# Local attention layers: three steps a unit, shifts on TensorE, 64-query blocks, powers on GpSimd

### Which function is being tuned?

```python
# macaron block on x (2, 1024, 128): global attention, MoE, then twice-applied local layers around a linear attention
def _layer(x, wqkv, qs, ksc, wo, lg, lb, w1, b1, w2, b2):   # DEPTH = 2, 8 heads of 64, WINDOW = 64
    h = shift_token(x)                  # second half of the channels from the token before
    q, k, v = split(h @ wqkv)
    q, k = l2norm(q) * qs, l2norm(k) * ksc
    q, k = rotary_xpos(q, k)
    o = local_attention(q, k, v)        # query i sees keys i-64 .. i, softmax
    x = x + o @ wo
    h = layernorm(shift_token(x)) * lg + lb
    a, g = split(h @ w1 + b1)
    return x + (a * gelu(g)) @ w2 + b2
```

### What was edited?

Each unit takes three steps: a (projection, norms, rotation), b (the whole attention) and c (the feed-forward part); there are as many steps as units plus two, with no gap. The shift before the projection is made as ScalarE copies the transposed tile one column on, the one before the feed-forward part by two matmuls with a 0/1 matrix. Queries are taken in blocks of 64 with 128 keys each; keys of a layer stay in one buffer, and values offset by half a tile are made by two DMAs a unit. VectorE adds the mask and takes the row maximum in one operation per head; the scale of the queries is applied in the exponential. GpSimd computes the reciprocal norms as powers. The bias of the down projection becomes a row of its weights.

The new lines of its core, in the order SyncE, TensorE, ScalarE, GpSimd, VectorE, each with its `step` last (the old lines stand in the listing above, and indentation is cut):

```diff
+        HALF = 2 * P
+        Sv = lambda g_, h: A[g_][:, h % 2, h // 2 % 2 * P:(h // 2 % 2 + 1) * P]
+        Tv = lambda g_, h: A[g_][:, h % 2, HALF + h // 2 % 2 * P:HALF + (h // 2 % 2 + 1) * P]
+        x2 = M[:, 3 * P:3 * P + D // 2]
...
+        def steps(body):
+            unit = lambda n: n if 0 <= n < NU else None
+            for i in range(NU + 2):
+                body(unit(i), unit(i - 1), unit(i - 2))
...
+                def step(a_, b_, c_):
+                    if a_ is not None:
+                        n = a_
+                        sp.wait_ge(v_ready, n + 1)
+                        if n >= 2:
+                            sp.wait_ge(o_psum, HG * (n - 1))
+                        sp.dma_start(VA[WIN:, n % 3, :, :], V[0:WIN, n % 2, :, :]).then_inc(va_in, 16)
+                        sp.dma_start(VA[0:WIN, (n + 1) % 3, :, :], V[WIN:, n % 2, :, :]).then_inc(va_in, 16)
+                steps(step)
+                sp.wait_ge(va_in, 32 * NU)
...
+                def transpose_in(n):
+                    l, t = layer(n), tile(n)
+                    if l > 0:
+                        pe.wait_ge(zout_ready, n - T + 1)
+                    if n >= 1:
+                        pe.wait_ge(v_ready, n)
+                    nc.tensor.transpose(Q[:, 2, 0:P], zin[l][:, t + 1, :], ident[:, :]).then_inc(h1T_psum, 1)
...
+                def scores(n, g_):
+                    l, t = layer(n), tile(n)
                     if g_ == 0:
+                        pe.wait_ge(kT_ready, n + 1)
+                        pe.wait_ge(qT_ready, n + 1)
+                        if n >= 1:
+                            pe.wait_ge(oT_ready, n)
+                    elif n >= 1:
+                        pe.wait_ge(zmid_ready, n)
+                    for h in heads_of(g_):
+                        r = slice(h % 2 * D1, (h % 2 + 1) * D1)
+                        for b in two:
+                            last = nc.tensor.matmul(Sv(g_, h)[b * WIN:(b + 1) * WIN, :], qT[n % 2][r, h // 2, b * WIN:(b + 1) * WIN],
+                                                    kT[l][r, h // 2, t * P + b * WIN:t * P + b * WIN + P], start=True, stop=True)
                     last.then_inc(s_psum, 1)
...
+                def transpose_p(n, g_):
+                    pe.wait_ge(exp_ready, HG * n + g_ + 1)
+                    for h in heads_of(g_):
+                        last = nc.tensor.transpose(Tv(g_, h), pr[g_][:, h % HH, :], ident[:, :])
                     last.then_inc(pT_psum, 1)
...
+                def values(n, g_):
+                    if g_ == 0:
+                        pe.wait_ge(va_in, 32 * (n + 1))
+                        pe.wait_ge(pTa_ready, n + 1)
+                    else:
+                        pe.wait_ge(pTb_ready, n + 1)
+                    for h in heads_of(g_):
+                        for b, v in ((0, VA[:, n % 3, h, :]), (1, V[:, n % 2, h, :])):
+                            last = nc.tensor.matmul(A[g_][b * WIN:(b + 1) * WIN, 0, (h % HH) * (D1 + 1):(h % HH + 1) * (D1 + 1)],
+                                                    pT[g_][:, h % HH, b * WIN:(b + 1) * WIN], v, start=True, stop=True)
                     last.then_inc(o_psum, 1)
...
+                def shift_in(n):
+                    l, t = layer(n), tile(n)
+                    pe.wait_ge(zmid_ready, n + 1)
+                    if n >= 1:
+                        pe.wait_ge(zout_ready, n)
+                    nc.tensor.matmul(x2, shift[:, 0, :], zmid[l][:, t + 1, D // 2:], start=True, stop=False)
+                    nc.tensor.matmul(x2, shift[:, 1, :], zmid[l][:, t, D // 2:], start=False, stop=True).then_inc(x2_psum, 1)
...
+                def step(a_, b_, c_):
+                    if c_ is not None:
+                        shift_in(c_)
+                    if b_ is not None:
+                        scores(b_, 0)
+                    if a_ is not None:
+                        transpose_in(a_)
+                    if b_ is not None:
+                        scores(b_, 1)
+                    if a_ is not None:
+                        project_k(a_)
+                    if c_ is not None:
+                        transpose_ff(c_)
+                    if a_ is not None:
+                        project_q(a_)
+                    if b_ is not None:
+                        transpose_p(b_, 0)
+                    if c_ is not None:
+                        up(c_)
+                    if b_ is not None:
+                        transpose_p(b_, 1)
+                        values(b_, 0)
+                        values(b_, 1)
+                    if c_ is not None:
+                        down(c_)
+                    if a_ is not None:
+                        project_v(a_)
+                    if b_ is not None:
+                        transpose_o(b_)
+                    if a_ is not None:
+                        transpose_k(a_)
+                    if b_ is not None:
+                        out(b_)
+                    if a_ is not None:
+                        transpose_q(a_)
...
+                def copy_h(n):
+                    l, t = layer(n), tile(n)
+                    act.wait_ge(h1T_psum, n + 1)
+                    nc.scalar.copy(hT[l][0:D // 2, t * P:(t + 1) * P], Q[0:D // 2, 2, 0:P])
+                    nc.scalar.copy(hT[l][D // 2:, t * P + 1:(t + 1) * P + 1], Q[D // 2:, 2, 0:P]).then_inc(hT_ready, 1)
...
+                def exp(n, g_):
+                    act.wait_ge(n_ready, HG * n + g_ + 1)
+                    for h in heads_of(g_):
+                        last = nc.scalar.activation(pr[g_][:, h % HH, :], yS[g_][:, h % HH, :], ACT.Exp,
+                                                    bias=nb[g_][:, h % HH:h % HH + 1], scale=rn[n % 2][:, h:h + 1])
+                    last.then_inc(exp_ready, 1)
...
+                def step(a_, b_, c_):
+                    if a_ is not None:
+                        copy_h(a_)
+                    if b_ is not None:
+                        exp(b_, 0)
+                    if c_ is not None:
+                        copy_h2(c_)
+                    if a_ is not None:
+                        square(a_, 1, k_psum, sqk_ready)
+                    if b_ is not None:
+                        exp(b_, 1)
+                    if a_ is not None:
+                        square(a_, 0, q_psum, sqq_ready)
+                    if b_ is not None:
+                        copy_p(b_)
+                    if c_ is not None:
+                        gelu(c_)
+                    if b_ is not None:
+                        copy_o(b_)
+                    if a_ is not None:
+                        copy_v(a_)
+                        copy_q(a_)
...
+                def inverse_norm(n, j, ready, sem):
+                    part = slice(j * H1, (j + 1) * H1)
+                    pool.wait_ge(ready, n + 1)
+                    nc.gpsimd.tensor_scalar(ss[n % 2][:, part], ss[n % 2][:, part], 1e-24, None, ALU.max).then_inc(clipped, 1)
+                    pool.wait_ge(clipped, 2 * n + 2 - j)
+                    nc.gpsimd.tensor_tensor(rn[n % 2][:, part], ss[n % 2][:, part], minus_half[:, part], ALU.pow).then_inc(sem, 1)
...
+                def scale_k(n):
+                    d3 = lambda buf: buf[n % 2][:, INNER:].rearrange("p (h d) -> p h d", d=D1)
+                    pool.wait_ge(rotk_sum, n + 1)
+                    pool.wait_ge(rnk_ready, n + 1)
+                    nc.gpsimd.tensor_tensor(d3(ra), d3(rb), bc(rn[n % 2][:, H1:, None], [P, H1, D1]), ALU.mult).then_inc(rotk_ready, 1)
...
+                def inverse_deviation(n):
+                    pool.wait_ge(var_ready, n + 1)
+                    nc.gpsimd.tensor_tensor(rv[:, 1:2], rv[:, 0:1], minus_half[:, 0:1], ALU.pow).then_inc(rv_ready, 1)
...
+                def step(a_, b_, c_):
+                    if c_ is not None:
+                        inverse_deviation(c_)
+                    if a_ is not None:
+                        add(a_, 1, abk_ready, rotk_sum)
+                        inverse_norm(a_, 1, ssk_ready, rnk_ready)
+                        scale_k(a_)
+                        add(a_, 0, abq_ready, rotq_ready)
+                        inverse_norm(a_, 0, ssq_ready, rnq_ready)
...
+                def soften(n, g_):
+                    dve.wait_ge(s_psum, HG * n + g_ + 1)
+                    if g_ == 0:
+                        dve.wait_ge(rnq_ready, n + 1)
+                    nc.vector.memset(gatebuf[:, 0:1], 0.0)
+                    m = min(tile(n), 1)
+                    for h in heads_of(g_):
+                        last = nc.vector.tensor_tensor_reduce(out=yS[g_][:, h % HH, :], in0=Sv(g_, h), in1=mask[:, m, :], scale=1.0, scalar=-3e38,
+                                                              op0=ALU.add, op1=ALU.max, accum_out=mx[g_][:, h % HH:h % HH + 1])
+                    ch.link(last)
```

(190 more changed lines are left out.)

337 lines of the change are left out of this document (67 added, 270 removed).

### What does the profiler show before the change?

The page is one execution under the profiler, slowest core; times in us unless marked ns, Lnnn a source line. Parts: engine busy times, 40 slices in busy tenths (PEclk is TensorE's granted clock), DMA queues, the critical chain, the costliest instruction groups (busy, mean ns, idle before and its releaser), DMA issues. The chain is left out here.

```text
span 1213.5 us, 16748 instructions; the slowest of 8 cores (1195.0 to 1213.5 us)
## 1 busy us (share of the span) xinstructions
PE 990.1 (82%) x5770; PEld 789.8 (65%) x5770; DVE 882.8 (73%) x2029; ACT 659.9 (54%) x1216; POOL 245.7 (20%) x198
## 2 busy tenths in 40 slices
PE   2883899999999999995774789999987459487775
PEld 1662688888888888884553467777776437165464
DVE  4777789898988899985784588888884355463562
ACT  3224677777777777773321367777775110155453
POOL 3700212121212212100240232222220020220220
PEclk9896899999999999998688799999997568678786
DMA  4005554525253454501800000000000100000000
GB/s 107 1 5 107 110 136 97 127 59 122 59 122 84 98 121 92 109 30 39 240 18 4 8 9 10 10 11 9 8 5 5 29 1 1 7 3 8 4 5 9
DMA packets 56069, 61.57 MB, mean 51 GB/s; under 512 B 29813, under 2 KB 39458, under 8 KB 55842
## 3 DMA queue, kind: packets, MB, share of 16 engines
q1 hardware_dynamic: 55986, 60.51, 21.7%
HBM read 32.11 MB, written 0.33 MB: 27 GB/s over the span
## 5 line engine op out<-in xcount | busy, mean ns | idle before, releaser
L1612 DVE TENSOR_TENSOR pTl<-Tp,pTh 128x512 fp32r<-128x512 f32 x256 | 164.5, 685 | 35.6 <-ACT pTh L1547 34.5
L1547 ACT CAST pTh<-Tp 128x512 fp32r<-128x512 f32 x256 | 137.8, 589 | 78.2 <-PE Tp L1476 78.2
L1558 ACT ACTIVATE y<-y,low 128x1024 f32<-128x1024 f32 x128 | 148.6, 1161 | 31.5 <-DVE low L1632 31.5
L1632 DVE CUSTOM_DVE_ANT_0 y<-S,bias 128x1024 f32<-128x1024 f32 x128 | 155.8, 1221 | 1.0 <-issue 0.9
L1476 PE MATMUL Tp<-ident,y 128*128 128x128 f32 x1024 | 134.8, 274 | 1.5 <-DVE pTl L1612 0.9
L1476 PEld LDWEIGHTS Tp<-ident,y 128*128 128x128 f32 x1024 | 116.9, 140 | 20.5 <-issue 6.5
L1452 PE MATMUL S<-packed 128*128 128x512 f32 x256 | 110.2, 430 | 10.8 <-DMA packed<-parts 10.8
L1453 PE MATMUL S<-packed 128*128 128x512 f32 x256 | 102.0, 398 | 0.0
L1490 PE MATMUL O<-pTh,V 128*128 128x512 f32 x256 | 100.9, 394 | 0.8 <-ACT oT L1538 0.8
L1490 PE MATMUL O<-pTl,V 128*128 128x512 f32 x256 | 100.1, 391 | 0.0
L783 POOL TENSOR_TENSOR ra<-rb,rn 128x1024 f32<-128x1024 f32 x22 | 41.8, 1901 | 214.8 <-DVE rn L884 214.8
(11 more groups left out here) (292 smaller groups left out, 2277.1 us busy)
## 6 DMA issues: line engine op xcount, KB each, us to landing
bias<-penalty SPq DMA_DIRECT2D x16, 960.0 KB, 7.3
packed<-parts SPq DMA_DIRECT2D x32, 384.0 KB, 4.0
packed<-parts SPq DMA_DIRECT2D x96, 128.0 KB, 3.8
w<-in_L_attn_w SPq DMA_DIRECT2D x8, 320.0 KB, 3.6
pick<-in_c_pick SPq DMA_DIRECT2D x1, 1536.0 KB
wqkv<-in_L_ffn_wqkv SPq DMA_DIRECT2D x2, 768.0 KB
hs<-z SPq DMA_DIRECT2D x44, 32.0 KB
hs<-z SPq DMA_DIRECT2D x44, 31.8 KB
```

The source lines that it names most:

```text
L1547: nc.scalar.copy(pTh[g % 2][:, j * NT // 2:(j + 1) * NT // 2, tok], Tp[:, j, :].rearrange("p (k n) -> p k n", n=P)).then_inc(p_hi, 1)
L1558: nc.scalar.activation(y[:, u % 3, :], y[:, u % 3, :], ACT.Exp, bias=low[:, u % 4:u % 4 + 1], scale=-1.0, accum_out=total[:, u:u + 1]).the ...
L1612: nc.vector.tensor_tensor(pTl[g % 2][:, ks, tok], Tp[:, j, :].rearrange("p (k n) -> p k n", n=P), pTh[g % 2][:, ks, tok].bitcast(f32), ALU ...
L1632: nc.vector.tensor_tensor_reduce(out=y[:, u % 3, :], in0=Sp[n % 2][:, :], in1=bias[:, h % 2, first - S + 1:first + 1][:, ::-1], scale=1.0, ...
```

### How fast was the old version?

| what | value |
|---|---|
| time, median of 3 | 1214.49 us (1214.02 to 1217.81) |
| the profiled execution's own time beside its span | slowest core 1213.5 us, the span shown |
| busy over the span | PE 82%, DVE 73%, ACT 54%, POOL 20% |
| first local stage | 659.9 to 949.9 us, 290 us for 16 units |
| its steady part, 693 to 924 us | PE busy 216.71 of 231 us, DVE 198.99, ACT 172.35, POOL 62.98; granted clock 0.99 |
| second local stage | from 1037.0 us to the end, 6 units |
| its halves, 1037 to 1123 and 1123 to 1210 us | PE busy 58.81 of 86 and 63.03 of 87 us; granted clock 0.76 and 0.77 |

### What happened to the run time?

The edit saved 2.4% of the run time.

The changed kernel takes 1186.09 us (median of 4, 1181.81 to 1189.25) against 1215.12 us before: a ratio of 0.9756, 95% interval 0.9731 to 0.9781. It is 29 us faster; 1157 us was predicted.

The account below looks back on a forecast made before the run. It took each step to be bound by a chain through the engines' fixed orders, 16.5 to 17 us; 1214 - 3 (first stage) - 51 (second) - 3 (setup and DMA starts) = 1157 us, range 1105 to 1198.

Parts of the forecast that it names:

- The second stage gives the gain: Second local stage, six units: eight steps without a gap, 11 + 6 x 17 + 9 = 122 us against 172.6.
- The step is a chain: Each step: a unit's whole attention, engines in fixed order, makes a chain of 16.5 to 17 us, against 15.31 before.
- Its marks: Within a step: values end at 10 us, TensorE waits at the down projection until 12.8, then 4.3 us more.
- The first stage: the term that was mis-sized: First local stage, 16 units: about 11 + 16 x 16.7 + 9 = 287 us against 290.
- the way to the slower side: TensorE's idle time drops its clock to 0.77 throughout, GpSimd's powers are slow: step 20 us, kernel 1225 us; slower 0.07.
- the fill and the drain: First stage: the 11 and 9 us added to its 16 steps of 16.7 us.
- the 3 us expected for setup and DMA starts: Whole kernel: last term of the sum, 3 us less for setup and DMA starts.
- Slow powers on GpSimd: GpSimd in each step: slow powers, with a falling TensorE clock, make a step 20 us, kernel 1225 us; slower 0.07.

### Why was the prediction right in direction and too low by 29 us?

**The time.** 1157 us was predicted (range 1105 to 1198), 1186 us measured, against 1215 before. The direction and the range held; of a forecast gain of 57 us half came.

**The second stage gives the gain: right.** It was to go from 172.6 to 122 us, since eight steps in a row replace a deep pipeline filled and drained twice. It went to 126.5. With two empty steps put between its layers it took 143.6 us and the kernel 1202.8 us. This is the main cause of the measured gain: the second stage gives 46 us, the first takes 19 of them back, 17.3 of these by TensorE's clock, as told below. Of the 46, 17 are shown to come from running on from one layer to the next. The other 29 came with 10 steps in place of 16 at the same granted clock of 0.77; that they are fills and drains, and not the smaller work of a step, is argued and not shown.

**The step is a chain: right.** The prediction followed the fixed orders of the engines and came to 16.5 to 17 us for a step, longer than the 15.31 before although each of the three busiest engines does less. At full clock it is 16.83 us. Its marks hold too: the values were to end after 10 us, the down projection to start at 12.8 and the rest to take 4.3; in the trace, from one shift before the feed-forward part to the next, they are at 9.8 and 12.4 us, and the rest takes 4.45. That a chain, and not an amount of work, sets the step is shown by two runs. With 22 more TensorE instructions a step in TensorE's idle time no full step was longer than 16.9 us. With the exponential's table loaded early, one instruction more on ScalarE, it was 15.91 us at full clock. The load takes 1.28 us and held up the exponentials by 0.95 us. The Trainium skill, in "ScalarE: Activation LUTs", section "What ACT_TABLE_LOAD costs", gives about 1283 ns for the load, and the trace agrees with 1283 ns. The same section has 186 ns plus 0.833 ns a column for an activation, and about 93 ns for each per-partition pointer operand. By these figures an exponential of 128 columns with two such operands is an estimated 479 ns; the trace has 484 ns.

**The first stage: the term that was mis-sized.** It was put at 287 us with the clock at full, and measured 309.4. The prediction named a falling clock only as the way to the slower side. In fact TensorE waits 2.58 us a step for the input of the down projection, and in two steps of three its granted clock stands at 0.50, that is 1.2 GHz, for some microseconds during or just after that wait; such steps take 18.5 and 19.3 us. With matmuls that nobody reads in that wait, all full steps were 16.83 us at a granted clock of 1.00, the stage 292.1 us, and the kernel 1168.7 us. So 17.3 us of the miss are the clock in the first stage and 3.1 in the second (126.5 against 123.4). The Trainium skill, in "TensorE: Matmul & The Clock Gate", section "What's actually happening", has it that the default is the throttled clock and activity releases it; by that rule, filling the wait restores the clock, and the trace agrees.

**The rest of the miss** is small. With the wait filled the first stage takes 292.1 us against 287: 2.1 of these 5.1 us are the step (16 times 16.83 against 16 times 16.7), the others the fill and the drain, put at 20 us. The second takes 123.4 against 122. Nothing came of the 3 us expected for setup and DMA starts, as the kernel outside the two stages takes 0.8 us more. Together: 17.3 + 3.1 + 5.1 + 1.4 + 3.8 = 30.7 us, which is the profiled span of 1187.5 us less 1157, within rounding.

**Slow powers on GpSimd: held to be a risk, and they are none.** A power of 8 columns takes 1.67 us, two of them a step, but with multiplications of 0.20 us in their place the step at full clock was 16.85 us and the kernel's ratio to before 0.9751 against 0.9756. In a steady step they end before anyone needs them.

**Where the saved work went.** In the first stage VectorE's busy time fell from 219.6 to 175.1 us and TensorE's from 253.6 to 230.9, and the stage became longer. The new order puts a unit's scores, exponentials, values and output in one step with few other matmuls to fill the waits; it trades idle time in each step, and with it the clock, for fewer steps to fill and drain. With 16 units that is a loss of 19 us, with six a gain of 46.

### What carries over to other kernels?

A shallower software pipeline gains with the fills and drains it saves and loses with each steady step, so count both per stage: here six units favoured it and sixteen did not. When a rewrite takes work off TensorE, look for the longest wait left in a step and read the granted clock behind it; the freed time can be paid back in half-rate matmuls. Matmuls put into the wait gave the clock back here, but they are no cure for every dip: with the early table load beside them, four of eight cores still ran the second stage at 0.81, with TensorE busy 49 of 50 us. A table load of ScalarE can be moved into a wait by a one-column activation, as long as ScalarE is idle there.

### What did the runs show that was not expected?

Adding 22 matmul instructions a step made the kernel 18 us faster (1187 to 1168.7 us). The dips are regular: steps of 16.83, 19.3 and 18.5 us repeat, with the same instructions and the same wait of 2.58 us in each. And with the exponential's table loaded early, which made the chain shorter by 0.92 us, the clock dipped more often: nearly all steps were below full clock, most at a mean of 0.90, where one in three had been at 1.00, so that only 10 of the 16 us expected arrived (1177.1 us). With the wait filled as well, the first stage's full steps were 15.9 us and the kernel took 1158 us.
